# Sorting normed tokens with one fp32 product per tile, and splitting the result afterwards

**Profiler page.** One profiled execution on the slowest core, in us unless ns is written; L12 is line 12 of the kernel. 1 busy time (PEld: TensorE's weight loads), 2 busy tenths in 40 slices (PEclk: granted clock), 3 DMA queues, 4 the chain that ended last, 5 costly groups with the idle time before them and its releaser, 6 DMA issues.

```text
span 134.8 us, 1543 instructions
## 1 busy us (share of the span) xinstructions
PE 104.3 (77%) x460; PEld 66.1 (49%) x464; DVE 88.0 (65%) x193; ACT 30.4 (23%) x48; POOL 74.7 (55%) x46
## 2 busy tenths in 40 slices
PE   6807998959999995988942022389999999999981
PEld 2202244525644433426520000268888888888861
DVE  4696499955775599942479999737555575456132
ACT  3021600007484375531251000020000210002210
POOL 8790029979875295999799999999000000000000
PEclk9996899996899999999997555579999999999999
DMA  4949999990804426069950000000000000000002
GB/s 120 386 107 111 167 345 153 393 324 24 304 12 117 197 51 263 0 185 428 421 216 0 0 0 0 0 0 0 2 0 5 0 0 0 0 0 5 0 0 78
DMA packets 5014, 14.87 MB, mean 110 GB/s; under 512 B 784, under 2 KB 1872, under 8 KB 3856
## 3 DMA queue, kind: packets, MB, share of 16 engines
q1 hardware_dynamic: 5008, 14.79, 35.9%
HBM read 13.12 MB, written 0.26 MB: 99 GB/s over the span
## 4 chain that ended last, share of the span: by engine, by line
PE 57%; DVE 23%; DMA 9%; ACT 3%; POOL 2%; issue 2%; SPq 1%; DVEq 0%
PE ps L712 55%; DVE z_part L654 12%; DMA q_stack<-m_part 4%; DMA q_stack<-q_part 3%; DVE xn L517 3%; DVE key_r L580 2%; DMA xs<-in_x 2%; DVE stats L509 1%; DVE z L517 1%; POOL rstd L383 1%; SPq L321 1%; POOL rstd L421 1%; ACT pT L466 1%; PE ps L727 1%; DVE less L585 1%
## 5 line engine op out<-in xcount | busy, mean ns | idle before, releaser
L409 POOL TENSOR_TENSOR w<-w,la 128x2048 f32<-128x2048 f32 x8 | 36.2, 4545 | 5.2 <-DMA w<-in_wr 5.1
L712 PE MATMUL ps<-w,picked 128*128 (+1 forms) x152 | 34.3, 380 | 0.6 <-DVE picked L688 0.6
L712 PEld LDWEIGHTS ps<-w,picked 128*128 128x128 f32 x152 | 28.4, 190 | 4.8 <-issue 1.0
L688 DVE SCALAR_TENSOR_TENSOR picked<-pair_r,hT 128x256 f32 (+1 forms) x38 | 16.7, 438 | 13.0 <-PE ps L712 11.5
L561 DVE CUSTOM_DVE_ANT_0 junk<-ps,mask 128x512 bf16<-128x512 f32 x32 | 20.5, 685 | 6.9 <-PE ps L712 6.9
L466 ACT ACTIVATE pT<-ps 128x1024 f32<-128x1024 f32 x16 | 16.1, 1020 | 16.2 <-PE ps L712 16.1
L654 DVE TENSOR_TENSOR z_part<-z,z_part 128x128 fp32r<-128x128 f32 x4 | 16.9, 4270 | 0.0
L712 PE MATMUL ps<-gather,z_part 128*128 128x512 f32 x8 | 4.5, 629 | 15.2 <-DVE z_part L654 13.5
L712 PE MATMUL ps<-q_stack,k_stack 96*128 96x512 f32 x32 | 13.7, 510 | 1.7 <-DMA q_stack<-m_part 1.7
L712 PE MATMUL ps<-k_stack,q_stack 96*128 96x512 f32 x32 | 13.7, 479 | 0.9 <-DMA q_stack<-q_part 0.6
L389 POOL TENSOR_SCALAR maskT<-adjT_i 128x512 bf16<-128x512 int32 x4 | 7.7, 1925 | 9.4 <-DMA adjT_i<-in_adjT 9.1
(11 more groups left out here) (108 smaller groups left out, 117.7 us busy)
## 6 DMA issues: line engine op xcount, KB each, us to landing
w<-in_wr SPq DMA_DIRECT2D x8, 1024.0 KB, 5.6
la<-in_late SPq DMA_DIRECT2D x1, 1478.0 KB, 7.6
adj_i<-in_adj SPq DMA_DIRECT2D x1, 1024.0 KB, 5.8
adjT_i<-in_adjT SPq DMA_DIRECT2D x1, 1024.0 KB, 7.4
k_stack<-k_part SPq DMA_DIRECT2D x3, 256.0 KB, 5.4
ea<-in_early SPq DMA_DIRECT2D x1, 483.0 KB, 3.6
q_stack<-q_part SPq DMA_DIRECT2D x3, 128.0 KB, 4.4
xs<-in_x SPq DMA_DIRECT2D x1, 256.0 KB, 2.9
```

The costliest lines, as they stand in the source:

```text
L409: nc.gpsimd.tensor_tensor(at, at, shared, ALU.add).then_inc(w_ready[l], 1)
L688: nc.vector.scalar_tensor_tensor(picked[:, n % 3], pair_r[:, bass.ds(t * P, P)].unsqueeze(1).to_broadcast([P, KH, P]), float(i), hT[l][:, ...
L712: return nc.tensor.matmul(o, a, b, start=start, stop=stop, skip_group_check=True, tile_position=pos)
```

**Timings so far.**

| what | us |
|---|---|
| median of the runs | 135.76 |
| span of the profiled execution | 134.8 |
| TensorE matmul busy | 104.3 |
| VectorE busy | 88.0 |
| ScalarE busy | 30.4 |
| GpSimd busy | 74.7 |

**Computes.**

```python
x = x + gnn_attention(layernorm(x), h_neigh, adj, ...)   # masked, 8 heads
flat = layernorm(x)                                      # z, [512, 128]
route = repeat(route_id, 512 // 64)                      # 16 experts, 64 groups
h = relu(flat @ Wi.T + bi)                               # [512, 256]
for l in range(2):
    shared = h @ Ws[l, 0].T + bs[l, 0]
    routed = h @ Wr[l, route].T + br[l, route]           # by each token's expert
    h = relu(shared + routed + h)
x = x + h @ Wo.T + bo
```

**Patch.**

`z` is no longer split. The sort is one fp32 product for each token tile into PSUM bank 0. ScalarE copies the sorted tokens from PSUM as the high part, and VectorE subtracts that part from the same PSUM bank to get the low part. `gather` is stored as fp32; `z_part` and its two semaphores go.

```diff
-        gather = sb("gather", [P, C, N], F32R)
+        gather = sb("gather", [P, C, N])
...
-        z_part = sb("z_part", [P, 2, C, D], F32R)
...
# ScalarE
-            for c in range(C):
-                act.wait_ge(z_ready, c + 1)
-                nc.scalar.activation(z_part[:, 0, c, :], z[:, c, :], ACT.Identity).then_inc(z_high, 1)
+            act.wait_ge(z_ready, C)
             nc.scalar.activation(x2[:].rearrange("p c d -> p (c d)"), ps[:, 1, :], ACT.Identity).then_inc(x2_ready, 1)
             act.wait_ge(zT_psum, 1)
-            nc.scalar.activation(zT_part[:, 0, :], ps[:, 2, :], ACT.Identity).then_inc(zT_high, 1)
+            nc.scalar.activation(zT_part[:, 0, :], ps[:, 0, :], ACT.Identity).then_inc(zT_high, 1)
...
# VectorE
-            for c in range(C):
-                dve.wait_ge(z_high, c + 1)
-                nc.vector.tensor_tensor(z_part[:, 1, c, :], z[:, c, :], z_part[:, 0, c, :].bitcast(F32),
-                                        ALU.subtract).then_inc(z_low, 1)
-            dve.wait_ge(zT_psum, 2)
-            nc.vector.tensor_copy(zT_part[:, 1, :], ps[:, 0, :]).then_inc(zT_low, 1)
+            dve.wait_ge(zT_high, 1)
+            nc.vector.tensor_tensor(zT_part[:, 1, :], ps[:, 0, :], zT_part[:, 0, :].bitcast(F32),
+                                    ALU.subtract).then_inc(zT_low, 1)
...
# TensorE
-            for n in range(2):
-                for c in range(C):
-                    pe.wait_ge(z_low if n else z_high, c + 1)
-                    ins = mm(ps[:, 0 if n else 2, :], z_part[:, n, c, :], gather[:, c, :], start=(c == 0),
-                             stop=(c == C - 1))
-                ins.then_inc(zT_psum, 1)
+            for c in range(C):
+                pe.wait_ge(z_ready, c + 1)
+                ins = mm(ps[:, 0, :], z[:, c, :], gather[:, c, :], start=(c == 0), stop=(c == C - 1))
+            ins.then_inc(zT_psum, 1)
```

More of the change, by code:

```diff
@@ L296, in gnn_ffn_kernel @@
         hT_ready = sem("hT_ready")
-        z_high = sem("z_high")
-        z_low = sem("z_low")
         h_low = sem("h_low")
```

**Effect.** Change in run time: -2.7%.

| | us |
|---|---|
| before, median of 4 runs | 135.77 (135.59 to 135.81) |
| after, median of 4 runs | 131.92 (131.35 to 132.7) |
| ratio after / before | 0.9732, 95% interval 0.9685 to 0.9778 |
| profiled execution of after | 131.35, span 129.6 |

The change makes the kernel faster: by the ratio 2.7%, which is 3.64 us of 135.77; the two medians are 3.85 us apart. The four runs lie in two pairs, 131.35 and 131.37, 132.46 and 132.7.

The account below looks back on a forecast made before the run. VectorE was taken to bound the stretch between the second normalization and the first expert pair. The sum was 135.76 - 6.9 (picks held, yet earlier) + 1.5 (clock) = 130.4 us, range 128.6 to 132.0.

Parts of the forecast that it names:

- the split would no longer bind: Before the input layer: four fp32 products end by 72.8 at the latest, the PSUM subtraction takes about 0.28 us.
- the first three picks would be held, one behind each addition, for a gain of 6.9 us: First layer's pairs: picks near 77.3, 81.8 and 86.3, then the stream; pair 2 started at 93.2 before.
- the clock would take back 1.5 us: TensorE mostly idles until 86.3, so work that ran at full clock before meets half clock, costing some 1.5 us.
- unheld picks (121 us): Near-side rival at the first layer's picks: not held, they give the full 15 us, about 121 us; no separate chance.
- The delay of the second layer's weights: Slower rival: picks and weight additions hold each other up, second layer's weights late, about 137 us; chance of slower 0.02.

**Why the prediction was right in kind, and where it missed.**

**The main cause.** The kernel got 3.6 us faster by the ratio of its runs (medians 135.77 and 131.92 us), although the input layer is finished about 15 us sooner (its first columns are read 6.6 us behind the start of the normed tokens `z` instead of 21.5), because the wait for GpSimd moved from one group of VectorE instructions to the next. Before, four subtractions with both operands in SBUF queued behind GpSimd's four weight additions and took 16.9 us. After the change they are gone, but the additions still run, and the picks of the first three pairs (VectorE masking a pair's tokens), which also read two SBUF operands, end one behind each of three additions: they took 2.12, 3.96 and 4.72 us. With the first operand of the first layer's picks read from PSUM instead (which leaves the mask out), and the additions untouched, a pick took 0.42 us and the kernel 123.54 us in the median, 0.897 of the kernel before. With the additions left out, the kernel after took 121.28 us, and the kernel before 119.37: the change has no worth of its own, it costs some 2 us where there is nothing to wait for, as its four fp32 products take 3.67 us against 2.30 for the eight fp32r ones and the split stands behind them.

The Trainium skill, page "SBUF — State Buffer", section "Who interferes with whom", says that a VectorE instruction with two SBUF inputs contends with a GpSimd instruction that reads SBUF, and that one with at most one SBUF input, outside the two-port modes, doesn't. The traces agree with that for the weight additions: 2.12 us for a pick with both inputs in SBUF, 0.42 us with one in PSUM, and 0.69 us for the new subtraction, which reads one part from PSUM beside an addition.

**That the split would no longer bind:** right. The sort took 3.67 us (bound given: 4.1), and the subtraction from PSUM took 0.69 us and wasn't held.

**That the first three picks would be held, one behind each addition, for a gain of 6.9 us:** right in kind, and the strongest step, drawn from one 64-column instruction that had taken 3.28 us beside an addition. The size was off. The forecast put the start of the third pair, from which the stream of pairs was to run unbroken, at 86.3 where `z` starts at 68.26, 18.0 us later; it was 18.8 us later (85.46 - 66.68). The additions got a little longer, 18.29 us against 18.05 (17.95 with unheld picks). The other half microsecond is between the end of the last addition and the stream, which the forecast put at the same time: the pick ended 0.28 us behind the addition, and the product started 0.27 us behind the pick. This term was 0.7 us too good: 6.2 us gained, not 6.9.

**That the clock would take back 1.5 us:** the kind was right and the size wrong, and this is the step that failed most. The return of the clock was read off the page's clock line of the kernel before (about 3 us after TensorE got busy) and carried over. It came back 5.1 us after the stream's start instead, at 90.5, and cost 2.5 us. With filler products in the waits the clock stayed full, and the kernel took 129.63 us in the median; its span behind `z` was 2.5 us shorter. So the stream lost half of its 5.06 us at half clock. How soon the clock returns differed by 2 us between two kernels with the same kind of gap; why it came later in the kernel after stays open.

Together: 5.4 us were forecast (6.9 - 1.5), and 6.2 - 2.5 = 3.7 came. The median, 131.92, lies just inside the range given (to 132.0), but the ratio times the median before, 0.9732 x 135.77 = 132.1, lies just outside it. The range went up 1.6 us from the forecast of 130.4, and the two terms together missed by 1.7: it had no room for both to fall short.

**The two rivals:** unheld picks (121 us) didn't come about. Made so by the PSUM operand, they gave 123.54 us in the median and 122.02 at best, so that their worth was nearly right. The delay of the second layer's weights, which was to give a slower kernel at 137 us, was 0.24 us and far off the path: the additions end at 84.9, and the second layer's first pair starts after 101.

**What to carry to other kernels.**

When a slow instruction turns out to be a short one that is held by another engine, ask what stands behind it in the queue and whether that would be held as well: the removed wait is worth only what isn't waited for again. Look for an instruction of the same operand kinds beside the same neighbour; here one of 64 columns foretold the hold. What ended the hold here was moving one operand to PSUM, or taking the neighbour out of the way. A saved stretch of waiting should be priced with the clock at which TensorE comes out of it.

**What the hardware showed beyond that.**

The first half of the program, which is the same in all these kernels but for the type in which `gather` is stored, ended at two different times. `z` started at 68.26, 68.48 and 68.43 us in the kernel before, in the one with picks from PSUM and in the kernel before without additions, and at 66.68, 67.12 and 67.21 in the three others. In the first three the granted clock from 32 to 36 us was 0.64, 0.63 and 0.63, in the others 1.00; in return the half clock between 8 and 18 us lasted 3.4 us in the first three and 6.8 in the others, so the time at half clock up to `z` is the same. The kernel with picks from PSUM and the kernel after have the same program up to there and fall on different sides, so the change isn't needed for it; why the clock differs, and whether this or the late clock makes the two pairs of run times (1.2 us apart), stays open.

Not every GpSimd instruction that reads SBUF holds a pick so. Beside the four of `scatter` (128x512, one SBUF tensor in, about 1.57 us each) most picks with two SBUF operands took 0.43 us. In the kernel after without additions, VectorE's timeline beside them (GpSimd has them from 71.63 to 77.96) reads:

```profile
75.63 1.74 DVE L683 SCALAR_TENSOR_TENSOR picked<-pair_r,hT 128x256 f32 x3 [0.16 <-DVE hT L656]
77.59 0.42 DVE L683 SCALAR_TENSOR_TENSOR picked<-pair_r,hT 128x256 f32 x1 [0.23 <-PE ps L707]
```

Two of the three took 0.43 us and one 0.77, still half of such an instruction. The first pick of all ran there from 74.22 to 74.65, between the second of the four's start (about 73.2) and its end (about 74.8). By the Trainium skill, page "SBUF — State Buffer", section "Who interferes with whom", any GpSimd instruction that reads SBUF would contend with such a pick. This one wasn't kept waiting for its neighbour's end, and here the measurement decides.

What the holding ones share is two SBUF operands, and not their width. GpSimd's next instructions behind the weight additions are the four narrow ones of `x2_bo` (128x128, two SBUF operands). In the kernel after, the two picks beside the first three of them read (timeline, 85.2 to 86.6 us):

```profile
85.11 1.26 DVE L680 SCALAR_TENSOR_TENSOR picked<-pair_r,hT 128x256 f32 x2
```

They took 0.67 us each and not 0.43, and each ended just behind one of these additions, which took 0.63 us themselves; the fourth, with no pick beside it, took 0.45. With the picks' first operand in PSUM all four took 0.45 to 0.46 us and the picks beside them 0.42. No run changed the number of operands of a GpSimd instruction alone, so what exactly sets `scatter` apart isn't shown.
